# Other places for steps at the joints of the rounds, and a gated product taken whole beside the lookup

**Profile.** One profiled execution on the slowest core, in us unless ns is written; L12 is line 12 of the kernel. 1 busy time (PEld: TensorE's weight loads), 2 busy tenths in 40 slices (PEclk: granted clock), 3 DMA queues, 4 the chain that ended last, 5 costly groups with the idle time before them and its releaser, 6 DMA issues.

```text
span 696.7 us, 6126 instructions
## 1 busy us (share of the span) xinstructions
PE 546.9 (78%) x1994; PEld 384.9 (55%) x1994; DVE 541.7 (78%) x635; ACT 401.3 (58%) x477; POOL 259.3 (37%) x189
## 2 busy tenths in 40 slices
PE   3889986851566666676489999875999996899998
PEld 1334333421445555454368778554778764688886
DVE  5999999979999999989768887587897977411113
ACT  5326325859998999769357775264777536111111
POOL 3785665640000000002266774455698462100000
PEclk9999999985688889888789999897999999899999
DMA  7000000010000000000302200214111020310001
GB/s 261 21 1 0 16 31 16 0 72 11 13 12 11 12 11 11 12 0 16 135 16 75 62 16 16 61 61 141 71 35 42 17 60 30 121 61 0 1 0 62
DMA packets 16384, 28.04 MB, mean 40 GB/s; under 512 B 2464, under 2 KB 4000, under 8 KB 16352
## 3 DMA queue, kind: packets, MB, share of 16 engines
q1 hardware_dynamic: 16352, 27.65, 12.1%
HBM read 19.25 MB, written 8.39 MB: 40 GB/s over the span
## 4 chain that ended last, share of the span: by engine, by line
PE 20%; DVE 19%; issue 17%; POOL 12%; ACT 8%; DMA 1%; DVEq 0%; POOLq 0%; ACTq 0%
DVE ring L1372 8%; PE ps_g L1148 7%; PE ps_u L1148 7%; PE ps_d L1179 6%; POOL packed L1082 3%; ACT ring L698 3%; DVE ring L1411 3%; ACT L896 2%; POOL km_rounds L1070 2%; DVE wl L1377 2%; POOL packed L1086 2%; POOL ek_rounds L1062 1%; DVE packed L679 1%; POOL packed L1078 1%; DMA xs_rounds<-in_x 1%
## 5 line engine op out<-in xcount | busy, mean ns | idle before, releaser
L698 ACT ACTIVATE ring<-packed,lut_in,lut_d 128x1536 f32<-128x1536 uint8 (+1 forms) x104 | 144.2, 1460 | 11.6 <-DVE ring L1372 11.5
L1148 PE MATMUL ps_g<-xh,wh 128*128 128x512 f32 x144 | 68.5, 476 | 89.8 <-DVE wl L1377 69.5
L1148 PEld LDWEIGHTS ps_g<-xh,wh 128*128 128x128 f32 x144 | 32.5, 226 | 103.2 <-DVE wl L1377 73.4
L1062 POOL TENSOR_SCALAR ek_rounds<-kb_rounds 128x512 f32<-128x512 f32 x16 | 27.1, 1692 | 167.2 <-DMA kb_rounds<-in_k 166.0
L1247 DVE TENSOR_TENSOR ps_u<-act_h,ps_u 128x512 f32<-128x512 f32 x35 | 24.2, 691 | 76.2 <-PE ps_u L1148 70.4
L1372 DVE COPY_PREDICATED ring<-packed,ring 128x3072 f32<-128x3072 uint8 (+1 forms) x26 | 80.6, 3106 | 0.8 <-PEq L220 0.8
L896 ACT ACT_TABLE_LOAD x54 | 69.3, 1283 | 1.0
L935 ACT ACTIVATE hh<-ps_u 128x512 fp32r<-128x512 f32 x35 | 20.9, 597 | 83.6 <-DVE ps_u L1247 83.6
L1148 PE MATMUL ps_g<-xh,wl 128*128 128x512 f32 x144 | 65.6, 456 | 0.0
L1148 PE MATMUL ps_g<-xl,wh 128*128 128x512 f32 x144 | 65.2, 453 | 0.0
L1148 PE MATMUL ps_u<-xh,wh 128*128 128x512 f32 x144 | 58.9, 409 | 0.5 <-DVE hl L1252 0.5
(11 more groups left out here) (233 smaller groups left out, 1342.5 us busy)
## 6 DMA issues: line engine op xcount, KB each, us to landing
kb_rounds<-in_k SPq DMA_DIRECT2D x16, 256.0 KB, 2.6
packed<-in_idx SPq DMA_DIRECT2D x11, 192.0 KB, 2.4
kb_first<-in_k SPq DMA_DIRECT2D x8, 256.0 KB, 5.5
xb_first<-in_x SPq DMA_DIRECT2D x8, 256.0 KB, 5.7
base_rounds<-in_x SPq DMA_DIRECT2D x8, 256.0 KB, 4.1
xs_rounds<-x_scratch SPq DMA_DIRECT2D x8, 256.0 KB, 3.0
y<-xs_rounds SPq DMA_DIRECT2D x8, 256.0 KB, 2.1
xs_rounds<-in_x SPq DMA_DIRECT2D x8, 256.0 KB, 3.0
```

The lines of the kernel that those rows point to most:

```text
L698: return nc.scalar.activation(dst, bit0, ACT.Identity, bias=v["lut_in"][:, 2 * n:2 * n + 1], scale=v["lut_d"][:, n:n + 1])
L1062: G.tensor_scalar(ek[u % 2], kb[u % 2], KMAX, None, ALU.min).then_inc(S["k_capped"], 1)
L1148: ins = nc.tensor.matmul(out, w[at][:, a], m[:, c, :], start=c == 0 and n == 0, stop=c == CC - 1 and n == 2)
```

**Starting point.**

| | before |
|---|---|
| median of 3 runs | 697.37 us (696.92 to 702.29) |
| the profiled execution's own time | 698.49 us |
| its span | 696.7 us |
| granted TensorE clock, mean | 0.904 |
| busy TensorE (PE) | 546.9 us, 78% |
| busy VectorE (DVE) | 541.7 us, 78% |
| busy ScalarE (ACT) | 401.3 us, 58% |
| busy GpSimd (POOL) | 259.3 us, 37% |
| table loads of ScalarE | 54, 69.3 us |

**Task.**

```python
def _bi_wkv(r, k, v, w, u, time_emb):
    tf = sigmoid(sum(time_emb, -1))[:, None, None]
    decay = exp(-exp(w))[None, :] * (0.5 + 0.5 * tf[:, :, 0])
    ek, ekv = exp(min(k, 30)), exp(min(k, 30)) * v
    # nf, df, nb, db: forward and backward scans a = a * decay + ekv, b = b * decay + ek
    euk = exp(min(u + k, 30))
    num, den = nf + nb - ekv + euk * v, df + db - ek + euk
    return sigmoid(r) * (num / max(den, 1e-8)) * (0.8 + 0.2 * tf)

def L0_ffn(h):                                   # h: first gated scan
    scores = softmax(h @ router_weight.T + router_bias)
    topk_w, topk_idx = top_k(scores, 8)
    return h * sum(topk_w) + einsum('tk,tkh->th', topk_w, expert_bias[topk_idx])

def L1_ffn(h):                                   # h: second gated scan
    gate, up = h @ lut[gate_idx].T, h @ lut[up_idx].T
    return (silu(gate) * up) @ lut[down_idx].T   # 512 -> 1376 -> 512

x = x + L0_ffn(_bi_wkv(x, k, k, L0_w, L0_u, cond))
x = x + L1_ffn(_bi_wkv(x, k, k, L1_w, L1_u, cond))
```

**Modification.** The change has two parts. In the lookup the gated product `h` is no longer split into a rounded part and a remainder: `high_early` on ScalarE and `low_early` on VectorE are gone, and `down` multiplies the two weight parts with the whole `h` in float32, two matmuls in place of three with rounded operands. `silu_early` and the first `silu_of` wait for `down` to be done with the buffer. In the rounds nearly all parts are numbered anew: a step's silu may be placed one or two parts ahead (`SILU_LEAD`), the tanh stands one part earlier, the gating of `base1` is split by chunk, two further places on VectorE (x.5 and x.75) are added, and a table says which remainders `xl` go to GpSimd.

```diff
-    FIRST_AT = (4, 6, 8, 10, 12, 14, 16, 18, 20, 22, 24)
-    SECOND_AT = (27, 28, 31, 34, 36, 38, 40, 42, 45, 47, 49)
+    FIRST_AT = (4, 6, 7, 9, 11, 13, 16, 18, 21, 22, 24)
+    SECOND_AT = (27, 29, 31, 34, 36, 39, 41, 43, 45, 46, 49)
...
+    SILU_LEAD = (1, 1, 1, 2, 1, 2, 1, 1, 2, 2, 1, 1, 2, 1, 2, 1, 1, 1, 2, 2, 2, 1, 1, 1)
+    SILU_AT = {part - SILU_LEAD[j - J0]: j for part, j in TAKEN_AT.items() if j > J0}
...
-    TANH_AT = ((24, 24, 24, 24), (48, 48, 48, 48))
-    GATE_AT = ((25, 25, 25, 25), (49, 49, 49, 49))
-    XHI_AT = ((2, 2, 2, 2), (25, 25, 25, 25), (49, 49, 49, 49))
-    XLO_AT = ((3, 3, 3, 4), (25, 26, 25, 26), (49, 50, 49, 50))
-    SUM_AT = (5, 26, 50)
-    ADD_AT = ((21, 21, 21, 21), (45, 45, 45, 45))
+    TANH_AT = ((23, 23, 23, 23), (47, 47, 47, 47))
+    GATE_AT = ((24, 24, 24, 24.5), (47, 47, 47, 48.5))
+    XHI_AT = ((2, 2, 2, 2), (24, 24, 24, 24), (48, 48, 48, 48))
+    XLO_AT = ((2, 2, 2, 3), (25, 25, 24.5, 25), (49, 49, 48.5, 48.75))
+    SUM_AT = (5, 28, 50)
+    ON_POOL = ((1, 3), (0, 1), (0, 1))
+    ADD_AT = ((21, 21, 21, 21), (45, 45, 45, 48))
...
-    LOGITS_AT, PICKED_AT, SPREAD_AT = (53, 83), (57, 89), (59, 91)
-    MIX_AT = ((60, 61, 62, 63), (93, 94, 95, 95))
+    LOGITS_AT, PICKED_AT, SPREAD_AT = (51, 83), (57, 89), (59, 90)
+    MIX_AT = ((60, 61, 62, 63), (93, 93, 94, 95))
...
-                    act.wait_ge(S["h_lo"], J0)
+                    act.wait_ge(S["down_done"], J0)
...
-                    act.wait_ge(S["h_lo"], j - 1)
+                    act.wait_ge(S["down_done"], j - 1)
...
-            def high_early(j):
...
-                nc.scalar.activation(hh[j % 2][:, :], v["act_h"][j % 2][:, :], ACT.Copy).then_inc(S["h_hi"], 1)
...
-                if part + 1 in TAKEN_AT:
+                if part in SILU_AT:
                     need(SILU)
-                    silu_of(TAKEN_AT[part + 1])
+                    silu_of(SILU_AT[part])
...
-                    if c % 2:
+                    if c in ON_POOL[r]:
                         input_low(r + 1, c)
...
-                pe.wait_ge(S["h_lo"], j + 1)
+                if j < J0:
+
+                    pe.wait_ge(S["h_full"], j + 1)
+                    h = v["act_h"][j % 2][:, :]
+                    parts = ((wh[at].bitcast(F32), h), (wl[at].bitcast(F32), h))
+                else:
+                    pe.wait_ge(S["h_lo"], j - J0 + 1)
+                    high, low = hh[j % 2][:, :], hl[j % 2][:, :]
+                    parts = ((wh[at], high), (wl[at], high), (wh[at], low))
...
-            def low_early(j):
-                dve.wait_ge(S["h_hi"], j + 1)
-                V.tensor_tensor(hl[j % 2][:, :], v["act_h"][j % 2][:, :], hh[j % 2][:, :].bitcast(F32),
-                                ALU.subtract).then_inc(S["h_lo"], 1)
...
+                mix_steps(3 * u + .5)
                 if now[1] is not None:
                     take(now[1])
+                mix_steps(3 * u + .75)
```

More of the change, by code:

```diff
@@ L723, in block_rest @@
     ZEROTH_AT = (0, 3)
-    FIRST_AT = (4, 6, 8, 10, 12, 14, 16, 18, 20, 22, 24)
-    SECOND_AT = (27, 28, 31, 34, 36, 38, 40, 42, 45, 47, 49)
+    FIRST_AT = (4, 6, 7, 9, 11, 13, 16, 18, 21, 22, 24)
+    SECOND_AT = (27, 29, 31, 34, 36, 39, 41, 43, 45, 46, 49)
     TAKEN_AT = {part: J0 + n for n, part in enumerate(ZEROTH_AT + FIRST_AT + SECOND_AT)}
+    SILU_LEAD = (1, 1, 1, 2, 1, 2, 1, 1, 2, 2, 1, 1, 2, 1, 2, 1, 1, 1, 2, 2, 2, 1, 1, 1)
+    SILU_AT = {part - SILU_LEAD[j - J0]: j for part, j in TAKEN_AT.items() if j > J0}
     PARTS = 3 * (U + 1)
-    TOP_AT, EXPS_AT, WEIGH_AT, HIGH_AT, LOW_AT = (16, 40), (17, 41), (18, 42), (19, 43), (19, 43)
-    HALF_AT = ((20, 20, 20, 20), (44, 44, 44, 44))
-    TANH_AT = ((24, 24, 24, 24), (48, 48, 48, 48))
-    GATE_AT = ((25, 25, 25, 25), (49, 49, 49, 49))
-    XHI_AT = ((2, 2, 2, 2), (25, 25, 25, 25), (49, 49, 49, 49))
-    XLO_AT = ((3, 3, 3, 4), (25, 26, 25, 26), (49, 50, 49, 50))
-    SUM_AT = (5, 26, 50)
-    ADD_AT = ((21, 21, 21, 21), (45, 45, 45, 45))
+    TOP_AT, EXPS_AT, WEIGH_AT, HIGH_AT, LOW_AT = (16, 40), (17, 40), (18, 42), (19, 43), (19, 43)
+    HALF_AT = ((20, 20, 20, 20), (43, 43, 43, 43))
+    TANH_AT = ((23, 23, 23, 23), (47, 47, 47, 47))
[5 more added lines that the diff above has]
+    ADD_AT = ((21, 21, 21, 21), (45, 45, 45, 48))
     MIXED_AT = ((21, 21, 22, 22), (45, 45, 46, 46))
-    LOGITS_AT, PICKED_AT, SPREAD_AT = (53, 83), (57, 89), (59, 91)
-    MIX_AT = ((60, 61, 62, 63), (93, 94, 95, 95))
+    LOGITS_AT, PICKED_AT, SPREAD_AT = (51, 83), (57, 89), (59, 90)
+    MIX_AT = ((60, 61, 62, 63), (93, 93, 94, 95))
     def due(table, at):
@@ L985, in silu_early @@
                 if j >= 2:
-                    act.wait_ge(S["h_lo"], j - 1)
+                    act.wait_ge(S["down_done"], j - 1)
                 nc.scalar.activation(v["act_h"][j % 2][:, :], ps_g[:, :], ACT.Silu).then_inc(S["silu_done"], 1)
-            def high_early(j):
-                act.wait_ge(S["h_full"], j + 1)
-                if j >= 2:
-                    act.wait_ge(S["down_done"], j - 1)
-                nc.scalar.activation(hh[j % 2][:, :], v["act_h"][j % 2][:, :], ACT.Copy).then_inc(S["h_hi"], 1)
             begin_round(act, "act", 1)
@@ L1006, in _ @@
                 high(p)
[L1007 to L1010, removed]
             need(LOG_EXP)
@@ L1165, in up @@
                     pe.wait_ge(weight_lo, looked_up(j, 1))
-                if j >= 1:
-                    pe.wait_ge(S["h_full" if j <= J0 else "h_lo"], j)
+                if 1 <= j <= J0:
+                    pe.wait_ge(S["h_full"], j)
+                elif j > J0:
+                    pe.wait_ge(S["h_lo"], j - J0)
                 into_hidden(j, CC * P, ps_u[:, :]).then_inc(S["up_done"], 1)
@@ L1177, in down @@
                     a = slice((2 * CC + c) * P, (2 * CC + c + 1) * P)
-                    for n, (w, m) in enumerate(((wh, hh), (wl, hh), (wh, hl))):
-                        ins = nc.tensor.matmul(ps_d[c][:, :], w[at][0:K, a], m[j % 2][0:K, :],
+                    for n, (w, m) in enumerate(parts):
+                        ins = nc.tensor.matmul(ps_d[c][:, :], w[0:K, a], m[0:K, :],
                                                start=at == 0 and n == 0, stop=at == FJ - 1 and n == 2)
@@ L1249, in low_of @@
             def low_of(j):
-                dve.wait_ge(S["h_hi"], j + 1)
+                dve.wait_ge(S["h_hi"], j - J0 + 1)
                 after_down(dve, j - 2)
@@ L1360, in mix_steps @@
                 for r, c in due(XLO_AT, part):
-                    if c % 2 == 0:
+                    if c not in ON_POOL[r]:
                         input_low(r + 1, c)
@@ L1398, in _ @@
                     low(p - 1)
-                if 2 <= p <= J0 or p == J0 + 2:
-                    low_early(p - 2 if p <= J0 else J0 - 1)
                 select(p, 1)
```

**Outcome.** The edit saved 3.6% of the run time.

The changed kernel takes 672.38 us (median of 4 runs, 670.65 to 672.84); the kernel before, run with it, 697.14 us (median of 4, 694.47 to 702.29). The ratio is 0.9635, 95% interval 0.9601 to 0.9669: 3.3 to 4.0% faster. The profiled execution took 671.98 us, its span is 670.2 us.

The account below looks back on a forecast made before the run. VectorE was taken to bound the lookup and TensorE the rounds, except at the joints. Gains of 6 + 5 + 4 + 1 = 16 us, less 3 for the scans, gave 684 us, range 676 to 695.

Parts of the forecast that it names:

- the lookup: VectorE sets the pace there; nine remainders of 0.68 us leave its path, about 6 us gained.
- the later joints: Second and third inputs in the rounds: earlier tanh and split gating save 5 us at one, 4 at the other.
- the renumbered steps: New step order in the rounds: 3 us either way, sum zero, with 1 us gained from fewer table loads.
- TensorE's longer float32 step: Lookup down step of eight float32 matmuls: 7 us, fitting since about 4 us more fit in a lookup step.
- The 740 us of a TensorE that scales by columns: Rival in the lookup: 1.76 us per float32 matmul, 14 us a down step; slower by over 1% had chance 0.12.
- The 0.85 us: Estimated time of one float32 matmul of 512 columns in the lookup's down step.
- 3 us given back: At the joints, 3 us of the summed gain were expected to be lost again to the scans.
- the minus 1: Gain of 1 us claimed for fewer table loads that delay a silu.

**Why the prediction was right in direction and too small.**

Forecast were 684 us, range 676 to 695; measured were 672.38 us after 697.14. The time fell below the range: about 25 us were gained, where 13 had been summed.

**The main cause.** TensorE is the limit of the kernel behind the lookup, and its waits there went, and with some of them the half clock behind them, stage by stage: in the trace 5.4 us at the first input's joint, 2.6 and 4.6 us at the two later ones, 4.0 and 3.9 us by the order of the steps within the two rounds; the lookup ahead of them gave 6.5 us. Run one at a time, the parts nearly add: the lookup's change alone took 0.89% off the time of before; undoing the first input's places, the later joints' places and the steps' places in the changed kernel gave back 0.65, 1.07 and 0.82% (differences of the ratios 0.9700, 0.9742 and 0.9717 from 0.9635, each to some 0.6 either way by the two intervals); together 3.43 of the 3.65%. Two steps of the prediction failed, and they are nearly all of the difference between the 13 us summed and the 26.5 us of the trace: the renumbered steps, counted as a gain of 1 us, gave 7.9, and the first input, for which there was no term, gave 5.4.

**Right: the lookup.** The prediction said that VectorE paces it, that nine remainders of 0.68 us leave, 6 us in all, and that TensorE's longer float32 step of about 7 us fits. Measured were 6.5 us in the lookup, 6.9 us for a float32 down step (eight times 0.86), and with one such VectorE operation put back beside each product, 4.9 of the 6.5 us went away, the median rising to 678.53 us. Where the other 1.6 us, at the lookup's end, come from is not shown. The 740 us of a TensorE that scales by columns from the router's matmuls did not come: 0.86 us a matmul, not 1.76. (The 22 us a step in that alternative would by the prediction's own figures, 9 less 2.8 plus 14, have been 20.) The 0.85 us that the prediction had estimated came in, but no row of the trace before fixed it. That most of the router's 0.22 us was fixed cost was a guess; a straight line through 0.22 us for 64 and 0.86 us for 512 columns bears it out (an estimate of 0.13 us fixed). That 0.85 came so close is in part luck.

**Right in sum: the later joints, with 3 us given back.** Forecast were 5 and 4 us less 3 that the scans give back, so 6; 2.6 and 4.6 came, 7.2 in sum. At the second input the wait fell as forecast, from 10.91 to 5.12 us, but 3.2 us were given back behind it. Only 1.2 of these are an idle wait that the scans cause: the gate step starts on the first chunk and waits again, 1.21 us, for the third one's remainder, which VectorE takes behind the scan's last ratio. Most of the rest is the clock, which the prediction did not price: the gate step ran at a granted clock of 0.50 where it had been 0.57, and took 7.5 us where it had taken 5.0; the up step behind it took 3.7 for 3.0. That the 3 us came out is in part luck. In the changed kernel with tanh, gating and remainders of the two later inputs at their old places the wait was 10.90 us again, and the kernel took 678.76 us.

**Wrong: the renumbered steps as "3 us either way, sum zero, minus 1".** They gained 7.9 us. The prediction had the mean busy share of the first round, 113.93 of 123 us, and took it for the whole story. But TensorE's idle time in the two rounds was mostly single waits that a place decides: 3.20 us for the weighed `base0` in the first; 1.39 us for a silu, 1.41 and 2.35 for router and mix, and 2.50 for a product's remainder in the second. The last of them only moved to an earlier step, where it is 2.49 us with an up step of 4.6 us behind it. And busy time itself hid a loss: behind the 3.20 us wait the up step ran at a granted clock of 0.57 and took 5.1 us in place of 3.1. Of the first round's 4.0 us the waits hold about 1 (4.0 us in sum before, 2.9 after); most of the others are the clock. With the steps, the leads of the silus, router and mix of the changed kernel all put back to their old places, waits of 3.21, 1.39, 1.40 and 2.37 us stood there again and the gain within the rounds fell from 7.9 to 0.0 us. With only the leads put back the kernel took 675.29 us; 2.9 of the second round's 3.9 us went, with waits of 2.66 us for a silu and 1.75 us for the router's weights in place of the one of 2.49. How much the leads hold of the first round's gain stays open. Table loads, to which the minus 1 was put down, hardly moved, 52 after 54.

**Missing: the first input.** The sum had no term for the input's joint right behind the lookup, although the table of places moves its remainders, too. The stage gained 5.4 us: waits of 1.39 and 2.06 us went, and an up step of 4.5 us at a granted clock of 0.61 took 3.1. With these four subtractions put back one part later in the changed kernel it took 675.83 us, TensorE waited 1.27 and 2.07 us again, and 4.2 of the 5.4 us were gone; the other 1.2 are the up step, which kept its clock there. With the lookup changed alone that joint gained 0.0 us, so a busier TensorE ahead of it is not the cause.

**The parts help each other a little.** With the new steps and the old places of the later inputs, TensorE waited 6.79 us for the third input, where it had waited 4.57: from the second input on it came 3.4 us sooner, the third input only 1.2. In the whole change that wait is 1.38 us.

**What to carry to other kernels.**

Where a fixed order of instructions feeds a busy engine, list that engine's single waits with their releasers, and price a reordering by the waits whose releaser it moves; a share of 93% busy in a stage still hid 4 us that places alone took out, as a matmul at half clock counts as busy, too. Go through every row of a changed table and find its joint in the trace, also those that the change's name does not mention. A step that lengthens work on an engine with room may well be paid for by a short operation that leaves the engine which paces the stage.

**What the runs showed of the hardware.**

A wait of TensorE can cost more than its length. At a granted clock of 1.00, the 2.4 GHz level, a step of twelve matmuls takes 2.80 us; behind the 3.20 us wait the up step took 5.1 us at 0.57, for most of it the 1.2 GHz level, and behind the joint's 10.91 us the gate step took 5.0 at 0.57. Shorter waits did so in some places only: behind waits of 0.82 and 1.35 us the changed kernel's up step took 3.1 us at 1.00; with an operation put back in the lookup, and the rounds' code the same, it took 4.4 at 0.67 behind 0.83 and 1.35 us; with the silus' leads put back it took 5.5 at 0.50 behind 1.11 and 1.35 us. Gains of 2 us in a stage can therefore be the clock's rather than the edit's. The Trainium skill ("TensorE: Matmul & The Clock Gate", What's actually happening) has the lower clock as the default state, which activity releases. The steps behind the long waits agree. In the lookup the busier TensorE had its clock rise from 0.76 to 0.84, but with the lookup changed alone nothing was gained by it at the first input behind it (0.0 us); VectorE paces that stage.
